# The head of the route stage prepared in the summary stage, and the first tile of the last stage made in the attention stage

## The chip, the core and the metric

The kernel runs on one core of one Trainium2 chip. The metric is the device time of one execution in microseconds (us), and lower is better. The engines are PE (TensorE, with its weight loads as PEld), DVE (VectorE), ACT (ScalarE) and POOL (GpSimd). SP (SyncE) does no arithmetic; it issues nearly all DMA transfers, in the order in which they stand in its program. POOL issues the indirect ones.

## The reference

Two layers of a gated cross-attention model run over x of 32 x 100 rows of 512 floats (3,200 rows, 25 tiles of 128), with a context of 32 x 361 rows. In short:

```
x = x + tanh(g_xattn[0]) * norm(norm(x) + summary(ctx)) * gamma + beta    # summary: scan and mean over 361 rows, two 512x512 projections
x = x + tanh(g_ffn[0])  * moe(norm(x))      # 16 experts, top 2, capacity 256, plus a shared expert of width 704
x = x + tanh(g_xattn[1]) * attend(norm(x), ctx)   # per batch: 100 queries on 361 + 100 keys, width 512
x = x + tanh(g_ffn[1])  * mlp(norm(x))      # block-quantized (32 elements, fp8) inputs and weights, width 2048
```

## The kernel before, in words

The program has five stages, each a block of its own: all engines meet at a barrier before the next stage begins.

1. **Summary** (`summary_phase`, to about 104 us). It streams the whole context through PE, eight times four batches: `crow` has eight buffers, `weigh(t)` weighs one four, and SP loads the fours in order, the four t when PE has finished the four t-2. Then two projections (`fin_ps`) give `sumrow` twice, and `summary`, in three bfloat16 parts.
2. **Route** (`route_phase`, to about 555 us). x is taken in five groups of five tiles; `part(t)` runs on every engine, and part t also computes the shared expert of group t-1. In a part, DVE takes the moments of x, POOL turns them into `rstd`, DVE makes `y`, PE gives the summary rows to it (`give_own`, by the matrix `own`) and DVE adds them from PSUM, then come a second normalization, the gain by `gamma_b`, POOL's sum into x (L605, in two halves of three and two tiles), a third normalization, PE's transposes (L933), their split into `xT` high and low, the logits (L947), the softmax and top 2 (`probs` to `sidx`), and POOL's ten indirect DMAs that scatter the rows to `slots_d` (L618). In part 0 there is no shared expert; in its places (`beside(t, q)`, at q of 2, 6 and 10) DVE makes the low halves of the three shared weights (`gs`, `us`, `ds_`, L703). Their raw values share one buffer, that of `hsT`, so SP loads the next when DVE has finished the one before. SP also clears `slots_d` with four DMAs of 2 MB (`zero_slots`). PE does not begin the shared expert before `raw_lo` is complete.
3. **Expert** (`expert_phase`), which the change doesn't touch.
4. **Attention** (`attention_phase`, about 850 to 1352 us), one batch b after another, with B = 32 and two batches to a projection. In between it quantizes and transposes one tile of `gateT` or `upT` per batch. `send(b)` on SP stores batch b of `x3_d`.
5. **Last** (`mx_phase`, from 1352 us on): 25 tiles. For each, `rows` on DVE and POOL normalizes, quantizes (`mx_scales`, `mx_round`) and scales, ACT and POOL split it into `xb` high and low, a DMA transpose (L1976) makes `xqT`, and PE runs `gate_up` (L2170, 96 matmuls per tile) and `down` (L2184). The next tile's rows are made while PE works.

DVE and the other engines run their own programs in order. `Steps.settle` makes an engine wait for its own earlier results, and `apart` is an empty instruction after a wait. The helpers (L93 to L121, L390 to L405) carry the lines of the functions that many stages call.

## Time and profile before

| what | us |
|---|---|
| median of three runs (2163.94 to 2165.03) | 2165.03 |
| the profiled execution, device time | 2167.38 |
| its span, first to last instruction | 2165.7 |
| route stage, first DMA issue after the barrier | at 104.77 |
| last stage, first DMA issue after the barrier | at 1352.63 |

The span is what the views measure; 1.7 us of the profiled execution's own time lie around it. PE is busy 88% of the span, DVE 67%, POOL 39%, ACT 28%. An idle engine costs time only where it is on the path that sets the end, so what counts is the stretches in which PE waits. In a timeline row, the first number is the start and the second the length in us; for a row with xN it is the length over the N instructions, and a bracket at the end says how long the engine had been idle and what ended that.

### The profile page before, as it was taken

Reading aid. Unit: us, or ns where it says so; the run is one execution under the profiler, and the core shown is the slowest. Engines: PE = TensorE matmul, PEld = TensorE weight load, DVE = VectorE, ACT = ScalarE, POOL = GpSimd, SP = SyncE. Lnnn points to the kernel's source line nnn. Section 1 sums busy time; section 2 is a strip of 40 time slices with the busy share of each in tenths; the row PEclk is TensorE's granted clock in tenths of the full one; section 3 lists DMA queues with packets and bytes.
Section 4 is the critical chain, followed back from the end, with each engine's and each line's share of the span. In section 5 each row is a group of like instructions: output and inputs, shape, how many; then the busy total and the mean of one; then the engine's idle time right before and its main releaser. Section 6 shows DMA issues by size and latency. Waiting matters only on the chain. (4 is left out here: it accounts for less than half of the span.)

```text
span 2165.7 us, 36480 instructions
## 1 busy us (share of the span) xinstructions
PE 1908.3 (88%) x12995; PEld 1159.9 (54%) x13071; DVE 1455.1 (67%) x2571; ACT 605.3 (28%) x1181; POOL 839.8 (39%) x698
## 2 busy tenths in 40 slices
PE   3527889899699982999999998699999999999997
PEld 1213555556477762788877886244444444444443
DVE  1076676672387773787788775577777777777774
ACT  0121231231266651444444442111111111111110
POOL 0054334421123324666666662233333333333332
PEclk7757999999899995999999999899999999999999
DMA  9574322301688855977887771333323332333232
GB/s 310 177 245 140 127 69 87 116 24 51 206 264 274 264 192 136 183 177 162 175 177 165 167 161 43 127 64 73 68 63 73 68 68 63 73 68 68 59 67 49
DMA packets 360953, 278.31 MB, mean 129 GB/s; under 512 B 249415, under 2 KB 278087, under 8 KB 360593
## 3 DMA queue, kind: packets, MB, share of 16 engines
q1 hardware_dynamic: 350704, 255.40, 45.1%
q0 software_dynamic: 10144, 21.53, 3.8%
q8 instruction: 65, 1.06, 0.2%
q14 instruction: 40, 0.32, 0.0%
HBM read 164.32 MB, written 60.34 MB: 104 GB/s over the span
## 5 line engine op out<-in xcount | busy, mean ns | idle before, releaser
L2170 PE MATMUL bank<-gateT,xqT 128*128 128x512 bf16 x1150 | 266.9, 381 | 27.4 <-DMA xqT<-mxb 21.2
L2170 PE MATMUL bank<-upT,xqT 128*128 128x512 bf16 x1200 | 275.3, 379 | 0.0
L2184 PE MATMUL bank<-downT,mhT 128*128 128x512 bf16 x1200 | 269.3, 381 | 6.6 <-DMA mhT<-hb 6.6
L2051 POOL TENSOR_TENSOR hq<-hr,hscale 128x1024 f32<-128x1024 f32 x50 | 95.6, 1912 | 292.8 <-DVE hr L2132 292.8
L2170 PEld LDWEIGHTS bank<-gateT,xqT 128*128 128x128 bf16 x1200 | 117.7, 98 | 168.5 <-DMA xqT<-mxb 21.3
L2184 PEld LDWEIGHTS bank<-downT,mhT 128*128 128x128 bf16 x1200 | 117.9, 98 | 150.2 <-DMA mhT<-hb 7.1
L2170 PEld LDWEIGHTS bank<-upT,xqT 128*128 128x128 bf16 x1200 | 117.4, 98 | 141.7 <-issue 0.2
L2122 DVE TENSOR_TENSOR hraw<-mact,bank 128x512 f32<-128x512 f32 x100 | 68.3, 683 | 128.1 <-ACT mact L2085 128.0
L2085 ACT ACTIVATE mact<-bank 128x512 f32<-128x512 f32 x100 | 59.2, 592 | 317.4 <-PE bank L2170 317.3
L1290 PE MATMUL bank<-xsT,gu 128*128 128x256 bf16 (+1 forms) x1152 | 130.5, 275 | 14.8 <-DVE gu L1205 14.0
L1812 PE MATMUL bank<-xgT,wT 128*128 128x200 bf16 x1536 | 137.0, 252 | 1.3 <-DVE xgT L1650 1.3
L1812 PEld LDWEIGHTS bank<-xgT,wT 128*128 128x128 bf16 x1536 | 133.3, 99 | 8.1 <-issue 6.0
L1290 PEld LDWEIGHTS bank<-xsT,gu 128*128 128x128 bf16 (+1 forms) x1152 | 116.9, 107 | 32.0 <-issue 21.3
L2054 POOL TENSOR_TENSOR hb<-hq,hb 128x1024 bf16<-128x1024 f32 x50 | 106.5, 2129 | 64.6 <-ACT hb L2081 64.6
L1496 POOL TENSOR_TENSOR V<-arow,V 128x512 bf16<-128x512 f32 (+1 forms) x96 | 123.5, 1312 | 19.6 <-ACT V L1566 19.6
L887 PE MATMUL bank<-xT,gs 128*128 128x384 bf16 (+3 forms) x720 | 114.6, 311 | 9.9 <-DVE hs L715 8.9
L887 PE MATMUL bank<-xT,us 128*128 128x384 bf16 (+3 forms) x720 | 109.9, 303 | 0.0
L2081 ACT ACTIVATE hb<-hq 128x1024 bf16<-128x1024 f32 x50 | 52.8, 1055 | 186.3 <-POOL hq L2051 186.3
L903 PE MATMUL bank<-ds_,hsT 128*128 128x512 bf16 (+1 forms) x440 | 102.1, 382 | 1.3 <-issue 0.4
L645 ACT ACTIVATE sg<-bank 128x384 f32<-128x384 f32 (+3 forms) x60 | 26.1, 436 | 265.7 <-PE bank L887 265.7
L887 PEld LDWEIGHTS bank<-xT,gs 128*128 128x128 bf16 (+1 forms) x720 | 71.5, 103 | 48.1 <-issue 15.7
L1093 POOL TENSOR_TENSOR dn<-down_raw,dn 128x1024 bf16<-128x1024 f32 x16 | 34.0, 2127 | 153.9 <-ACT dn L1118 153.9
(248 smaller groups left out, 3595.4 us busy)
## 6 DMA issues: line engine op xcount, KB each, us to landing
crow<-in_ctx SPq DMA_DIRECT2D x32, 512.0 KB, 7.4
arow<-in_ctx SPq DMA_DIRECT2D x32, 512.0 KB, 6.1
gu_raw<-in_L_ffn_w_gate SPq DMA_DIRECT2D x16, 704.0 KB
gu_raw<-in_L_ffn_w_up SPq DMA_DIRECT2D x16, 704.0 KB
slots_d<-zeros SPq DMA_DIRECT2D x4, 2048.0 KB, 13.9
xs<-slots_d SPq DMA_DIRECT2D x16, 512.0 KB, 4.9
...
```

Source lines behind the costliest of these rows:

```text
L887: ins = pe.matmul(bank[2 * (q % 2) + v][0:rows_, 0:tn * P].rearrange("r (t q) -> r t q", q=P), w_[:, w, c, i0:i0 + rows_], xT[:, t0:t0 + t ...
L903: ins = pe.matmul(bank[4 + j % 3][:, :], hT[0:rows_, a, c, j * P:(j + 1) * P], ds_[0:rows_, w, c, :], start=n == 0, stop=n == 17)
L1290: ins = pe.matmul(bank[(k + m) % 2][0:rows, u * CAP:(u + 1) * CAP], gu[k][:, w, u, c, i0:i0 + rows], xsT[k][:, a, c, :], start=n == 0, sto ...
L1496: pool.tensor_tensor(v[0:rows, r, LO, :], rows_of[0:rows, r, :], v[0:rows, r, HI, :], ALU.subtract).then_inc(v_lo, 1)
L1812: ins = pe.matmul(bank[4 + q % 4][:, 0:NB * S], wT[:, h, c, w, (q % DC) * P:(q % DC + 1) * P], xgT[u][:, a, c, :], start=n == 0, stop=n == 11)
L2051: pool.tensor_tensor(blocks(hq[j][:, :]), blocks(hr[:, :]), wide(hscale[:, :], MXB), ALU.mult).then_inc(hdq_done, 1)
L2054: pool.tensor_tensor(hb[j][:, LO, :], hq[j][:, :], hb[j][:, HI, :], ALU.subtract).then_inc(hq_lo, 1)
L2081: act.activation(hb[j][:, HI, :], hq[j][:, :], ACT.Copy).then_inc(hq_hi, 1)
L2085: act.activation(act_g[v][:, :], bank[v][:, :], ACT.Silu).then_inc(silu_done, 1)
L2122: dve.tensor_tensor(hraw[:, v * D:(v + 1) * D], act_g[v][:, :], bank[2 + v][:, :], ALU.mult).then_inc(h_done, 1)
L2170: ins = pe.matmul(bank[2 * u + v][:, :], xqT[k][:, a, c, :], w[:, h, c, i0:i0 + D], start=n == 0, stop=n == 11)
L2184: ins = pe.matmul(bank[6 + k][:, :].rearrange("p (r q) -> p r q", r=4), hT[j][:, a, c, :], downT[:, h, 2 * j + c // 4:16:4, c % 4, :], sta ...
```

## The change

**First part.** The summary stage also does what the head of the route stage did for group 0: it loads `gw`, `gamma_b`, `beta_b` (ahead of the third four of the context) and the first five tiles of x (behind the last four), makes the constants, `own`, `gwT`, the gains, the moments and `rstd` of x, and `y`. The route stage starts at `give_own`, whose last two tiles use banks 0 and 1 and wait for nothing. The three raw shared weights get buffers of their own, SP issues their loads and the four `zero_slots` at once, and DVE makes the low halves in 11 pieces (`AT`).

**Second part.** In the attention stage SP reads rows 0 to 127 of `x3_d` back at b = 26. DVE takes their moments at b = 28, normalizes and finds the block scales at b = 29, and rounds at b = 30; POOL scales and splits at b = 31, ACT makes the high half behind the loop, and SP transposes into `xqT[0]` ahead of the store of the last batch. The last stage begins with PE's `gate_up` on it, and the rows of tile 0 are left out there.

```
--- before.py
+++ after.py
...
+                sp.dma_start(x[:, :, :], x_f.rearrange("(t p) d -> p t d", p=P)[:, 0:GT, :]).then_inc(x_in, 16)
             @block.gpsimd
             def _(pool):
...
+                st.did(pool.memset(g["zeros"][:, :], 0.0))
+                st.did(pool.memset(power[:, :], -0.5))
+                st.did(pool.memset(own[:, :], 1.0))
+                st.did(pool.memset(g["before"][:, :], 1.0))
+                st.did(pool.memset(g["ones"][:, :], 1.0))
+                st.did(pool.memset(g["counts"][:, :, :], 0.0))
+                st.did(pool.iota(iota_i[:, :], pattern=[[1, E]], base=0, channel_multiplier=0))
+                st.settle()
+                st.did(pool.affine_select(out=own[:, :], in_=own[:, :], compare_op=ALU.is_ge, fill=0.0,
+                                          base=0, pattern=[[1, TOK]], channel_multiplier=-S))
+                st.did(pool.tensor_copy(g["iota_f"][:, :], iota_i[:, :]))
...
+                st.did(pool.affine_select(out=g["before"][:, :], in_=g["before"][:, :], compare_op=ALU.is_ge,
+                                          fill=0.0, base=-1, pattern=[[1, P]], channel_multiplier=-1))
...
+                                   base=S - 1, pattern=[[-1, TOK]], channel_multiplier=S).then_inc(made, 1)
+                pool.wait_ge(gb_in, 32)
+                apart(pool)
+                pool.wait_ge(act_tanh, 1)
+                for row in (beta_b, gamma_b):
+                    pool.tensor_scalar(row[:, :], row[:, :], gains[:, 0:1], None, ALU.mult).then_inc(made, 1)
+                pool.wait_ge(stat_done, 1)
+                apart(pool)
+                rsqrt(pool, st, rstd[:, :], mv[:, :, 1], power[:, :], rstd_done)
...
+                        act.wait_ge(gw_ps, 1)
+                        act.activation(gwT[:, HI, :, :], bank[4][:, 0:DC * E].rearrange("p (c e) -> p c e", c=DC),
+                                       ACT.Copy).then_inc(gw_hi, 1)
...
+                dve.wait_ge(gw_hi, 1)
+                dve.tensor_tensor(gwT[:, LO, :, :], bank[4][:, 0:DC * E].rearrange("p (c e) -> p c e", c=DC),
+                                  gwT[:, HI, :, :], ALU.subtract).then_inc(gw_lo, 1)
+                dve.wait_ge(x_in, 16)
+                row_stats(dve, st, lambda j: x[:, j, :], stats, range(GT))
+                row_moments(dve, st, stats, mv, GT, stat_done)
                 for n in range(2):
                     dve.wait_ge(fin_ps, 1 + 2 * n)
                     dve.tensor_tensor(sumrow[:, n, :], bank[6 + n][0:B, :], bias2[:, n, :],
                                       ALU.add).then_inc(fin_dve, 1)
+                    if n == 0:
+                        dve.wait_ge(rstd_done, 1)
+                        for j in range(GT):
+                            dve.tensor_scalar(y[:, j, :], x[:, j, :], mv[:, j, 0:1], rstd[:, j:j + 1],
+                                              ALU.subtract, ALU.mult).then_inc(y_done, 1)
                 dve.wait_ge(fin_dve, 2)
...
+                    if t == 6:
+                        pe.wait_ge(gw_in, 16)
+                        pe.wait_ge(sq_ev, 5)
+                        for c in range(DC):
+                            ins = pe.transpose(bank[4][:, c * E:(c + 1) * E], gw[:, c * P:(c + 1) * P],
+                                               ident[0:E, 0:E])
+                        ins.then_inc(gw_ps, 1)
...
+        def own_bank(t, j):
+
+            return bank[4 + j % 3] if later(t, 1) or j < 3 else bank[j - 3]
+
...
+
+            n, c = i // DC, i % DC
+            if n < 2:
+                return n, [(src[:, c, :], high[:, c, :], low[:, c, :]) for src, (high, low) in raw_parts(n)]
+            (src, (high, low)), (rest, (rest_high, rest_low)) = raw_parts(2)
+            if c < 2:
+                two = slice(2 * c, 2 * c + 2)
+                return n, [(src[:, two, :], high[:, two, :], low[:, two, :])]
+            return n, [(src[:, 4, :], high[:, 4, :], low[:, 4, :]), (rest, rest_high, rest_low)]
+        PIECES = 2 * DC + 3
+
+        AT = {6: (0, 1), 7: (2,), 9: (3,), 10: (4, 5), 12: (6, 7), 13: (8, 9), 14: (10,)}
...
+                    sp.dma_start(raw_parts(n)[0][0], w.rearrange("(c p) i -> p c i", p=P)).then_inc(raw_in[n], 16)
                 whole, rest = raw_parts(2)
-                sp.dma_start(whole[0], ws_down[0:5 * P, :].rearrange("(c p) d -> p c d", p=P)).then_inc(raw_in, 16)
-                sp.dma_start(rest[0], ws_down[5 * P:IS, :]).then_inc(raw_in, 16)
-                for n in range(2, 4):
+                sp.dma_start(whole[0], ws_down[0:5 * P, :].rearrange("(c p) d -> p c d", p=P)).then_inc(raw_in[2], 16)
+                sp.dma_start(rest[0], ws_down[5 * P:IS, :]).then_inc(raw_in[2], 16)
+                for n in range(4):
                     zero_slots(n)
...
+                        if n or later(t, 1):
+                            pool.wait_ge(stat_done, t * 3 + n)
+                            apart(pool)
+                            rsqrt(pool, st, rstd[:, :], mv[:, :, 1], power[:, :], rstd_done)
...
                     if not shares(t):
-                        if q % 4 == 2:
-                            n = q // 4
+                        for i in AT.get(q, ()):
+                            n, parts = raw_piece(i)
                             dve.wait_ge(raw_hi, n + 1)
-                            for src, (high, low) in raw_parts(n):
...
-                    dve.wait_ge(x_in, t * 16 + 16)
-                    row_stats(dve, st, lambda j: x[:, j, :], stats, range(GT))
-                    row_moments(dve, st, stats, mv, GT, stat_done)
                     if later(t, 1):
+                        dve.wait_ge(x_in, t * 16)
+                        row_stats(dve, st, lambda j: x[:, j, :], stats, range(GT))
+                        row_moments(dve, st, stats, mv, GT, stat_done)
                         dve.wait_ge(xT_ps, t * GT)
                         dve.wait_ge(rows_hi, t)
...
+                    if not shares(t):
+                        beside(t, 12)
                     dve.wait_ge(logit_ps, t + 1)
...
+                    if not shares(t):
+                        beside(t, 13)
                     add_shared(t, 0)
...
+                    if not shares(t):
+                        beside(t, 14)
                     for j in range(2, GT):
...
-                            pe.wait_ge(raw_lo, 3)
+                            pe.wait_ge(raw_lo, PIECES)
                         gate_up(t, 0)
...
+                    if b == B - 6:
+                        for k in range(2):
+                            sp.wait_ge(x3_out[k], 16)
+                        apart(sp)
+                        sp.dma_start(row0[:, :], x3_d[0:P, :]).then_inc(row0_in, 16)
+                sp.wait_ge(hi0, 1)
+                apart(sp)
+                sp.wait_ge(lo0, 1)
+                apart(sp)
+                sp.dma_start_transpose(xqT[0][:, :, :, :].rearrange("p h c s -> p (h c) s"),
+                                       xb0[:, :, :].rearrange("p h d -> p (h d)")).then_inc(turned0, 16)
                 send(B - 1)
+                sp.wait_ge(turned0, 16)
                 for k in range(2):
                     sp.wait_ge(x3_out[k], B * 8)
...
+                        rsqrt(pool, st, rstd0[:, :], mv0[:, 1:2], power0[:, :], rstd0_done)
+                    if b == B - 1:
+                        pool.wait_ge(round0, 1)
+                        pool.tensor_tensor(blocks(near0[:, :]), blocks(near0[:, :]), wide(scale0[:, :], MXB),
+                                           ALU.mult).then_inc(dq0, 1)
+                        pool.wait_ge(hi0, 1)
+                        pool.tensor_tensor(xb0[:, LO, :], near0[:, :], xb0[:, HI, :], ALU.subtract).then_inc(lo0, 1)
             @block.scalar
             def _(act):
...
+                act.wait_ge(dq0, 1)
+                act.activation(xb0[:, HI, :], near0[:, :], ACT.Copy).then_inc(hi0, 1)
                 attended_hi(B - 1)
...
+                    if b == B - 4:
+                        dve.wait_ge(row0_in, 16)
+                        st.did(dve.bn_stats(stats0[:, :], row0[:, :]))
+                        st.settle(alone=True)
+                        dve.bn_aggr(mv0[:, :], stats0[:, :]).then_inc(stat0, 1)
+                    if b == B - 3:
+                        dve.wait_ge(rstd0_done, 1)
+                        dve.wait_ge(stat0, 1)
+                        dve.tensor_scalar(row0[:, :], row0[:, :], mv0[:, 0:1], rstd0[:, 0:1],
+                                          ALU.subtract, ALU.mult).then_inc(norm0, 1)
+                        dve.wait_ge(norm0, 1)
+                        mx_scales_by(dve, st, row0[:, :], amax0[:, :], scale0[:, :], inv0[:, :], wleast[:, :])
+                    if b == B - 2:
+                        mx_round(dve, st, row0[:, :], inv0[:, :], near0[:, :], step0[:, :])
+                        dve.tensor_tensor(near0[:, :], near0[:, :], step0[:, :], ALU.subtract).then_inc(round0, 1)
                 attended_lo(B - 1)
...
-                for k in range(2):
-                    load(xin, k, k, xin_in)
-                    load(xres, k, k, xres_in)
+                load(xin, 1, 1, xin_in)
...
-                turn_rows(0, 0)
                 load_down(HI)
-                sp.wait_ge(xn_done, 1)
                 load(xin, 2, 0, xin_in)
+                for k in range(2):
+                    load(xres, k, k, xres_in)
...
                 def part(t, k):
-                    pe.wait_ge(xT_in[k], dma_count(t, k))
+                    if later(t, 1):
+                        pe.wait_ge(xT_in[k], row_count(t, k))
```

The order of SP's DMAs at the head of the route stage, before:

```order
L508 DMA gw<-in_L_ffn_gate_w 16x512
L509 DMA x<-in_x 128x5x512
L511 DMA gamma_b<-in_L_xattn_gamma 128x512
L511 DMA beta_b<-in_L_xattn_beta 128x512
L522 DMA hsT<-in_L_ffn_ws_gate 128x4x704
L516 DMA slots_d<-zeros 128x16x512
L522 DMA hsT<-in_L_ffn_ws_up 128x4x704
L516 DMA slots_d<-zeros 128x16x512
L528 DMA hsT<-in_L_ffn_ws_down 128x5x512
L529 DMA hsT<-in_L_ffn_ws_down 64x512
L516 DMA slots_d<-zeros 128x16x512 x2
L542 DMA x_d<-x 128x5x512
```

and with the change:

```order
L253 DMA x<-in_x 128x5x512
L226 UNCONDITIONAL_BRANCH
L584 UNCONDITIONAL_BRANCH
L592 DMA raw<-in_L_ffn_ws_gate 128x4x704
L592 DMA raw<-in_L_ffn_ws_up 128x4x704
L594 DMA raw<-in_L_ffn_ws_down 128x5x512
L595 DMA raw<-in_L_ffn_ws_down 64x512
L588 DMA slots_d<-zeros 128x16x512 x4
L608 DMA x_d<-x 128x5x512
L611 DMA x<-in_x 128x5x512
```

The first four loads are in the summary stage now (there the load of x is the row ahead of the branches), `hsT` has become `raw`, and the four clears stand together, behind the three weights and ahead of the first store of x (`x_d<-x`).

DVE in group 0 of the route stage, before, from the second normalization on:

```order
L721 TENSOR_SCALAR y<-y,mv,rstd 128x512 x5
L776 TENSOR_TENSOR y<-y,gamma_b 128x1536
L776 TENSOR_TENSOR y<-y,gamma_b 128x1024
L703 TENSOR_TENSOR us<-hsT,us 128x2816
L390 BN_STATS stats<-x 128x6 x5
L397 BN_AGGR mv<-stats 128x2 x4
L398 BN_AGGR mv<-stats 128x2
L721 TENSOR_SCALAR y<-x,mv,rstd 128x512 x5
L703 TENSOR_TENSOR ds_<-hsT,ds_ 128x2560
L703 TENSOR_TENSOR ds_<-hsT,ds_ 64x512
L794 TENSOR_TENSOR xT<-bank,xT 128x512 x5
L798 TENSOR_REDUCE nmax<-bank 128x5
```

and with the change, the same place:

```order
L798 TENSOR_TENSOR y<-y,gamma_b 128x1536
L798 TENSOR_TENSOR y<-y,gamma_b 128x1024
L729 TENSOR_TENSOR gs<-raw,gs 128x704 x2
L457 BN_STATS stats<-x 128x6 x3
L729 TENSOR_TENSOR gs<-raw,gs 128x704
L457 BN_STATS stats<-x 128x6 x2
L464 BN_AGGR mv<-stats 128x2 x4
L465 BN_AGGR mv<-stats 128x2
L729 TENSOR_TENSOR gs<-raw,gs 128x704
L746 TENSOR_SCALAR y<-x,mv,rstd 128x512 x5
L729 TENSOR_TENSOR us<-raw,us 128x704 x2
L816 TENSOR_TENSOR xT<-bank,xT 128x512 x5
```

The low halves of `us` and `ds_` (L703) have become pieces (L729): two ahead of the moments of x's first three tiles, one within these moments, one behind them, two on either side of the `xT` rows; of the remaining three two stand between `counts` and `hit`, and one behind `sidx`. The low half of `gs` (128x2816) stood ahead of the first of the rows shown of before and is not there any more.

SP at the seam of the attention and the last stage, before:

```order
L1432 DMA x_d<-xrow 100x512
L1425 DMA_TRANSPOSE KT<-V 128x8x128 x2
L1425 DMA_TRANSPOSE KT<-V 128x8x112
L1432 DMA x_d<-xrow 100x512 x4
L1390 UNCONDITIONAL_BRANCH
L1964 UNCONDITIONAL_BRANCH
L1967 DMA mxin<-x_d 128x512
L1967 DMA mxres<-x_d 128x512
L1967 DMA mxin<-x_d 128x512
L1967 DMA mxres<-x_d 128x512
L1976 DMA_TRANSPOSE xqT<-mxb 128x8x128
```

and with the change:

```order
L1452 DMA_TRANSPOSE KT<-V 128x8x128 x2
L1452 DMA_TRANSPOSE KT<-V 128x8x112
L1459 DMA x_d<-xrow 100x512
L1452 DMA_TRANSPOSE KT<-V 128x8x128 x2
L1452 DMA_TRANSPOSE KT<-V 128x8x112
L1459 DMA x_d<-xrow 100x512 x3
L1502 DMA_TRANSPOSE xqT<-xb 128x8x128
L1459 DMA x_d<-xrow 100x512
L1417 UNCONDITIONAL_BRANCH
L2035 UNCONDITIONAL_BRANCH
L2038 DMA mxin<-x_d 128x512
L2071 DMA downT<-down_d 128x8192
```

The transpose into `xqT` stands ahead of the last store of attention, and the last stage starts with a load of tile 1's rows (`mxin`), the weights (`downT`) and no transpose; the one for tile 1 is its first.

## Rows read from the trace of the kernel before

**Rows 1.** The page, part 4: share of the span on the chain that ended last.
```profile
PE 34%; DVE 2%; POOL 1%; DMA 0%; issue 0%; ACT 0%; POOLq 0%; DVEq 0%; SPq 0%
```

**Rows 2.** Timeline, head of the route stage: start us, length us, engine, line, operation.
```profile
104.77 0.31 SPq L508 DMA_DIRECT2D gw<-in_L_ffn_gate_w  x1
...
113.90 4.01 PE L875 MATMUL bank<-summary,own 32*128 32x512 bf16 x9 [6.83 <-POOL own L566]
...
123.98 6.57 DVE L703 TENSOR_TENSOR gs<-hsT,gs 128x2816 bf16<-128x2816 f32 x1
130.47 3.05 DVE L390 BATCH_NORM_STATS2 stats<-y 128x6 f32<-128x512 f32 x5
...
135.80 2.37 DVE L721 TENSOR_SCALAR y<-y,mv,rstd 128x512 f32<-128x512 f32 x5 [1.73 <-POOL rstd L405]
...
138.21 2.90 DVE L776 TENSOR_TENSOR y<-y,gamma_b 128x1536 f32<-128x1536 f32 x2
...
155.54 4.53 PE L933 MATMUL bank<-ident,y 128*128 128x128 f32 x20 [32.20 <-DVE y L721]
...
165.40 0.24 DVE L798 TENSOR_REDUCE nmax<-bank 128x5 f32<-128x80 f32 x1 [0.65 <-PE bank L947]
...
167.32 0.92 DVE L803 TENSOR_TENSOR probs<-probs,rsum 128x80 f32<-128x80 f32 x1
...
173.67 0.17 DVE L856 TENSOR_TENSOR sidx<-slot,over 128x10 uint32<-128x10 f32 x1
...
174.86 1.27 POOL L618 DMA_INDIRECT slots_d<-rows,sidx  x1 [6.72 <-issue]
...
187.67 0.27 POOL L403 TENSOR_SCALAR rstd<-mv 128x5 f32<-128x5 f32 x1
```

**Rows 3.** Timeline, attention's end and the last stage's start.
```profile
1348.05 0.75 DVE L1727 SCALAR_TENSOR_TENSOR xrow<-bank,grinv,xrow 100x512 f32<-100x512 f32 x1 [2.90 <-PE bank L1873]
...
1352.63 0.38 SPq L1967 DMA_DIRECT2D mxin<-x_d  x1
...
1355.37 0.69 DVE L2107 BATCH_NORM_STATS2 mstats<-mxin 128x6 f32<-128x512 f32 x1 [6.58 <-DMA mxin<-x_d]
...
1365.69 1.24 SPq L1976 DMA_TRANSPOSE xqT<-mxb  x1
...
1369.20 4.61 PE L2170 MATMUL bank<-gateT,xqT 128*128 128x512 bf16 x11 [21.19 <-DMA xqT<-mxb]
...
1373.64 2.75 PE L2170 MATMUL bank<-upT,xqT 128*128 128x512 bf16 x12
```

**Rows 4.** Line L605, all its instructions: ns, shortest, median, longest.
```profile
L605 POOL TENSOR_TENSOR x<-y,x x10: 2607/3422/5188, 140.0 to 452.2; 128x1536 f32<-128x1536 f32 x5, 128x1024 f32<-128x1024 f32 x5
```

**Rows 5.** Timeline, DVE, second group of the route stage.
```profile
241.22 3.68 DVE L803 TENSOR_TENSOR probs<-probs,rsum 128x80 f32<-128x80 f32 x1
```

**Rows 6.** Timeline, POOL, the same place.
```profile
239.76 5.03 POOL L608 TENSOR_TENSOR rows<-y,rows 128x2560 bf16<-128x2560 f32 x1 [12.63 <-ACT rows L673]
```

**Rows 7.** Stretches of the summary stage: us, busy by engine, PEclk, DMA share, GB/s.
```profile
20.00:40.00 20.00, 7.28 (x36) 2.03 (x40) 0.47 (x1) 0.74 (x2) 0.00 (x0) 0.63 1.05 339
60.00:85.00 25.00, 13.37 (x100) 6.94 (x100) 0.00 (x0) 6.26 (x14) 0.00 (x0) 0.83 0.92 288
```

**Rows 8.** Timeline, end of the summary stage.
```profile
95.56 0.68 DVE L308 TENSOR_TENSOR sumrow<-bank,bias 32x512 f32<-32x512 f32 x1 [65.53 <-PE bank L382]
...
100.75 0.68 DVE L308 TENSOR_TENSOR sumrow<-bank,bias 32x512 f32<-32x512 f32 x1 [4.51 <-PE bank L382]
```

**Rows 9.** DMA over 104 to 156 us in 40 slices.
```profile
GB/s 6 60 131 397 406 219 339 404 413 386 387 389 385 240 2 0 0 0 0 0 0 63 349 377 298 380 383 385 387 107 0 0 0 0 87 328 279 256 369 387
```

**Rows 10.** Stretches of the attention stage's last batches, columns as in rows 7.
```profile
1302.30:1314.00 11.70, 11.70 (x112) 8.46 (x111) 11.05 (x23) 5.42 (x12) 7.62 (x8) 1.00 0.28 58
1322.00:1332.00 10.00, 10.00 (x105) 7.77 (x103) 7.38 (x19) 3.11 (x8) 2.32 (x2) 1.00 0.01 2
1332.00:1342.00 10.00, 9.07 (x104) 7.14 (x103) 4.37 (x11) 2.77 (x7) 2.31 (x2) 1.00 0.08 22
```

206 lines of the change are left out of this document (87 added, 119 removed).

## The prediction

> **What bounds the kernel now.** I read the page's chain first: 34% of the span is PE's own work on it and all else is 3% [rows 1]. It reaches back only to 1352.57 us, so what lies before a barrier has to be asked by stage. I then listed, stage by stage, who waited longest for whom, and read the timelines around PE's longest waits. Two stand out, both at the head of a stage. In the route stage, from 104.77 us, PE waits 32.2 us at one stroke for DVE's rows, before its first transposes [rows 2]; PE has given 15 small products by then and does nothing on the shared expert. Everything later in that stage runs one group behind another, so what counts is when group 1 can start. At the head of the last stage PE stands still for 21.2 us [rows 3]: from the first issue at 1352.63 to the first product at 1369.20 a load, the moments, the quantizing, the scaling, the splitting and a DMA transpose of tile 0 follow one another, with nothing beside them.
>
> In the summary stage the DMA engines are full to 85 us [rows 7], so the context stream sets its pace, and DVE is almost idle: 65.53 us before the first `sumrow`, 4.51 us between the two [rows 8]. In attention PE is the full one (11.7 of 11.7, 10 of 10 us), but around 1302 to 1314 DVE is too, at 11.05 of 11.70 us; from 1322 on it has 2.6 us in ten free, then 5.6 [rows 10].
>
> **Price in the summary stage.** The queue gets 32 + 2 x 256 KB ahead of the third four of the context: 0.557 MB at 339 or 288 GB/s [rows 7] is 1.6 to 1.9 us, and since the stream has no gap it shifts the whole stage; I take **+1.7**. If the four-step ring of buffers had slack it would be 0; if the 128-fold reading of one 2 KB row went at half the rate, 3.4. The tiles of x (1.31 MB) stand behind the last four and land about 4.6 us after the stream's end at 85 + 1.7, at 91.3. Their moments take as long as those of y: 130.47 to 135.80 is 5.3 us with POOL's `rstd` [rows 2], of which DVE holds 3.6. DVE is done at 94.9, and the first `sumrow` is due at 95.56 + 1.7 = 97.3: cover of 2.4 us, and what x is later than that is paid in full. `y` takes 2.37 us in the 4.51 us hole between the two `sumrow` [rows 2, 8]: free. POOL's constants lie in the first 20 us, where at worst DVE's few rows on `wcol` wait for POOL; the context stream is the slower then, with its engines full [rows 7].
>
> **The route stage.** I lay out group 0 anew, in us from the stage's start, beside before (104.77 taken off) [rows 2].
> - PE's 15 products go at 4.01 / 9 = 0.446 each: 6.7. The last addition follows at 7.5 (before 19.2, at `gs`).
> - Moments and `rstd` 5.3, normalizing 2.37, `gamma` 2.90 in two instructions of 3/5 and 2/5: 18.1.
> - POOL's L605 takes 3.42 and 2.61 us for its halves [rows 4]. The low halves are now pieces. A piece of 704 elements costs, at the rate of `gamma` (2.90 us for 2,560), 0.80 us, one of 1,024 costs 1.16. But a DVE instruction with both operands in SBUF stands still while POOL works: `probs` took 3.68 us, to 244.9, while POOL's L608 ran to 244.79 [rows 5, 6]; the same instruction took 0.92 in group 0 [rows 2]. So I let DVE's pieces and POOL's long sums exclude one another. POOL's first half 18.1 to 21.5; two pieces to 23.1; POOL's second to 25.7; the third piece to 26.5; moments of the last two tiles (1.2), the rest of that chain (5.3 - 3.05 = 2.3, the fourth piece inside it): 30.0. Third normalization: 32.4 (before, transposes at 50.8).
> - PE's transposes 4.53, then ACT and DVE on the last tile 1.2: 38.1, with pieces five and six hidden under them. Pieces seven and eight: 39.7, and `nmax` stands there (before 60.6: 21 us gained so far).
> - Now something is given back. L608 starts about when `nmax` does [rows 6], at 39.8, and holds `probs` to 44.8; `probs` ends at 45.0 (before 63.5). From there to `sidx` it is 5.43 us [rows 2], plus two pieces of 1.16, less 0.4 of the wait for PE's ranks that they cover: 52.3, against 68.9.
>
> That is **-16.6**. The scatter starts 1.19 us behind `sidx` and ten of them take 12.8 us (174.86 to 187.67) [rows 2]; then POOL makes group 1's `rstd`, DVE its `y`, and PE goes on. PE's own start on the shared expert waits for the eleventh piece, about 53.5, ahead of that, so the shift by 16.6 goes through to the stage's end. Bounds: if every piece met a POOL sum at its start (three more meetings of about 1.2 us, half a part of L605), -13; if none did, the pieces would end 3.2 us sooner and `probs` 3.4 more, -23. I take the middle reckoning, because the one row that shows such a meeting shows a whole wait.
>
> The Trainium skill says the same as a rule ("SBUF - State Buffer", section "Who interferes with whom"): a VectorE instruction with two SBUF inputs and a GpSimd instruction that reads SBUF hold a shared port in turns, and whoever issues first keeps it to its end. By it the stage gains 16.6; by bare durations of rows, 23. The 3.68 us row agrees.
>
> Behind SP's queue stand 4.2 MB of weights, 8.4 MB of clears, the store of x and its reload, 15.2 MB. At the 385 GB/s of the full slices [rows 9] the weights and clears are through by 35 us, the store, issued at 32.4, by about 40, and group 1's x is in at 46. It is needed at 53.5, and costs nothing before 62.7, since `rstd` waits for POOL's scatters until 66 anyway.
>
> **The attention stage.** Moments of `row0` (b = 28) fall where DVE is full: as in the last stage, 0.69 for one and 1.0 with the aggregate [rows 3]; PE's `output` waits for DVE's `oT` right behind: +0.9. Normalizing and scales (b = 29) are about 1.8 us and the rounding (b = 30) 3.1, in stretches with 2.6 and 5.6 us of idle DVE [rows 10]; I take +0.1 and 0. Sum **+1.0**, with 0 below (all hidden) and 5.8 above (all on the path). SP's transpose waits for POOL's and ACT's halves; they stand ahead of DVE's last `add`, which starts at 1348.05 and ends at 1348.8 [rows 3]; by the lengths of POOL's and ACT's operations they are ready some 5 us before. The transpose's 3.5 us to PE's start (1365.69 to 1369.20) [rows 3] fit in front of the barrier.
>
> **The last stage.** PE may start with the stage: 1369.20 - 1352.63, less 0.3 for PE's own start: **-16.3**. What follows (`rows` of tile 1, the low half of `downT`) hangs on PE's first product as before and moves along; tile 1's load lands 2.7 us after its issue (1352.63 to 1355.37), and DVE wants it only after PE's first 7 us.
>
> PE ran its first 11 products in 4.61 us after 21 us of rest, the next 12 in 2.75 [rows 3]: 2.1 us of slow clock (half the full 2.4 GHz). Now the rest before it is some 5 us. I leave the 2.1 us in, since PE rests across the barrier still, and keep them as a gain in the range. The Trainium skill ("TensorE: Matmul & The Clock Gate", Part 1) says that the gate follows how busy PE was recently; by it the shorter rest may keep the clock, and the sum would be 2.1 us lower.
>
> **Sum.** 1.7 - 16.6 + 1.0 - 16.3 = -30.2 us. The profiled execution took 2167.38 us, 2.35 above the median of the runs shown, so 2137.2 on its own scale and 2165.03 - 30.2 = **2134.8** as a median.
>
> **Rivals.**
> - *Both gains, more in the route stage* (no meetings of DVE and POOL, clock kept): -37 to -39, 2127. For it: the meetings I lay out are my reckoning, only one is a row. Chance 0.05.
> - *The route gain is lost*: something other than the scatter sets group 1, for instance x, which comes behind the four clears. Then -16.3 + 2.7, 2151. Against it: 16 us of margin. 0.05.
> - *The last stage's gain is lost*: tile 0 isn't ready, and the last store of attention, which stands behind it on SP, is held. From 1348.8 on each us of lateness costs one; at 15 us late 2150. Against it: 5.5 us of margin and a nearly idle POOL. 0.05.
> - *Within 0.2%*: both of these together. 0.01.
> - *Slower*: the queue of 15.2 MB at the head of the route stage. If x of group 1 lands after 62.7 us each us costs one; the kernel gets slower once it lands after 62.7 + 30.2 = 93, that is if the queue moves less than 163 GB/s. The loaded slices show 219 to 413 [rows 9]; at 150 GB/s it would land at 101, 8 us above before: 2173. 0.02.
> - *The forecast*, 2130 to 2141: 0.82.
>
> **How the numbers follow.** 0.2% (4.3 us) is about what a measurement of this kernel can tell from no change. Faster takes all but the last two cases before the forecast: 0.97; same 0.01; slower 0.02. The range goes from 2129 (route -19, clock kept) to 2142 (route -13, attention +3, summary +3), and leaves out some 2 in 10 with the tails.
>
> **What would show it.** Right: PE's first `give_own` within 1 us of the route stage's first issue; `sidx` near 52 and the first scatter near 53.5 us from it; `probs` of group 0 ending with POOL's L608; the summary stage longer by 1 to 3 us; PE's first product in the last stage within 1 us of the first issue; `output` of batch 28 about 1 us late. Wrong: DVE's moments of group 1 released by DMA later than 62 us; the first `sumrow` waiting for x's moments; SP's `xqT` transpose after 1346 on the old scale; a gap on PE at tile 1.

## The result and the profile after

The changed kernel took 2136.56 us (median of four runs, 2133.55 to 2138.77), the kernel before 2164.49 beside it: a ratio of 0.9869, 95% interval 0.9853 to 0.9885, or 27.9 us less where 30.2 were forecast. Measured a second time it gave 2137.13 against 2164.91, again 0.9869 (0.9849 to 0.9889). The time lies in the forecast's range, 1.8 us above the 2134.8 that the sum gave. The parts came out less well: added up as the runs size them they make 25.1 us, and 2.8 more were measured. The profiled execution spans 2134.6 us.

The page's chain again speaks only of the last stage, as in [rows 1]:

```profile
PE 34%; DVE 2%; POOL 0%; issue 0%; DMA 0%; ACT 0%; POOLq 0%; DVEq 0%; SPq 0%
```

The timeline of the changed kernel's summary stage (start, duration, engine, line, operation, what the engine waited for) answers [rows 8]:

```profile
84.79 5.07 PE L394 MATMUL bank<-crow,wcol 128*32 128x512 f32 x24 [3.63 <-DMA crow<-in_ctx]
87.61 3.07 DVE L457 BATCH_NORM_STATS2 stats<-x 128x6 f32<-128x512 f32 x5 [5.86 <-DMA x<-in_x]
95.22 0.68 DVE L363 TENSOR_TENSOR sumrow<-bank,bias 32x512 f32<-32x512 f32 x1 [4.00 <-PE bank L449]
95.83 2.35 DVE L368 TENSOR_SCALAR y<-x,mv,rstd 128x512 f32<-128x512 f32 x5
100.41 0.68 DVE L363 TENSOR_TENSOR sumrow<-bank,bias 32x512 f32<-32x512 f32 x1 [2.23 <-PE bank L449]
```

x lands at 87.6, 3.7 us sooner than laid out (91.3), its moments end well ahead of the first `sumrow`, and `y` fits in the hole between the two. The timeline of the route stage's head, from the first issue at 104.33, answers [rows 2, 5, 6]:

```profile
104.33 0.37 SPq L592 DMA_DIRECT2D raw<-in_L_ffn_ws_gate  x1
104.38 6.55 PE L897 MATMUL bank<-summary,own 32*128 32x512 bf16 x15 [4.00 <-PEq L159]
121.28 4.33 POOL L640 TENSOR_TENSOR x<-y,x 128x1536 f32<-128x1536 f32 x1 [4.28 <-DVE y L798]
122.25 4.11 DVE L729 TENSOR_TENSOR gs<-raw,gs 128x704 bf16<-128x704 f32 x1
125.58 2.98 POOL L640 TENSOR_TENSOR x<-y,x 128x1024 f32<-128x1024 f32 x1
126.28 3.02 DVE L729 TENSOR_TENSOR gs<-raw,gs 128x704 bf16<-128x704 f32 x1
129.23 1.87 DVE L457 BATCH_NORM_STATS2 stats<-x 128x6 f32<-128x512 f32 x3
135.81 2.37 DVE L746 TENSOR_SCALAR y<-x,mv,rstd 128x512 f32<-128x512 f32 x5 [1.41 <-POOL rstd L472]
145.65 0.23 DVE L822 TENSOR_REDUCE nmax<-bank 128x5 f32<-128x80 f32 x1
145.71 5.02 POOL L643 TENSOR_TENSOR rows<-y,rows 128x2560 bf16<-128x2560 f32 x1 [9.93 <-ACT rows L703]
147.56 3.27 DVE L827 TENSOR_TENSOR probs<-probs,rsum 128x80 f32<-128x80 f32 x1
158.02 0.17 DVE L882 TENSOR_TENSOR sidx<-slot,over 128x10 uint32<-128x10 f32 x1
159.22 1.31 POOL L653 DMA_INDIRECT slots_d<-rows,sidx  x1 [8.49 <-issue]
```

PE starts with the stage, and the first scatter is at 54.89 us instead of 70.09. Two things bear on what follows. Two of DVE's pieces take 4.11 and 3.02 us beside POOL's two sums, and the moments behind them start only at 129.23. `probs` meets POOL's L643 (145.71 to 150.73) and ends with it. It had met the same sum in the kernel before, for a shorter time: there the 0.92 us of [rows 2] end at 168.24, and POOL's L608 at 168.14:

```profile
163.10 5.04 POOL L608 TENSOR_TENSOR rows<-y,rows 128x2560 bf16<-128x2560 f32 x1 [10.02 <-ACT rows L673]
```

The head of the last stage answers [rows 3]:

```profile
1338.27 0.37 SPq L2038 DMA_DIRECT2D mxin<-x_d  x1
1338.52 4.22 PE L2232 MATMUL bank<-gateT,xqT 128*128 128x512 bf16 x11 [4.96 <-PEq L172]
```

The 21.19 us of standing are gone: PE is 0.25 us behind the first issue. Since single executions differ by some us, I cut the profiled execution of every kernel at the same six events, each read from a row of its timeline (the first issue of a stage on SP's queue, the first scatter on POOL). The label is the one under which a kernel stands below.

| kernel | summary | to first scatter | rest of route | expert | attention | last | span |
|---|---|---|---|---|---|---|---|
| before | 104.77 | 70.09 | 387.51 | 253.32 | 536.94 | 813.07 | 2165.7 |
| changed | 104.33 | 54.89 | 389.63 | 253.36 | 536.06 | 796.33 | 2134.6 |
| changed, again | 105.01 | 54.88 | 389.70 | 252.67 | 536.75 | 796.29 | 2135.3 |
| head only | 110.44 | 54.89 | 389.60 | 253.10 | 533.94 | 812.33 | 2154.3 |
| last only | 104.25 | 69.90 | 387.41 | 253.30 | 536.30 | 796.74 | 2147.9 |
| pieces apart | 106.47 | 47.25 | 389.59 | 255.02 | 537.02 | 796.95 | 2132.3 |
| rows early | 107.29 | 44.43 | 389.65 | 252.90 | 535.60 | 797.03 | 2126.9 |
| rows behind | 102.76 | 54.27 | 390.09 | 253.42 | 536.25 | 796.71 | 2133.5 |
| rows tripled | 109.25 | 54.90 | 389.61 | 253.39 | 536.11 | 796.44 | 2139.7 |
| tile 0 in gaps | 105.32 | 54.91 | 388.24 | 254.00 | 534.41 | 795.72 | 2132.6 |
| all | 106.15 | 44.45 | 389.65 | 253.25 | 533.78 | 795.62 | 2122.9 |
| all, behind | 103.08 | 44.84 | 390.49 | 253.01 | 533.71 | 795.77 | 2120.9 |
| clears twice | 106.47 | 63.45 | 391.92 | 252.80 | 535.77 | 797.19 | 2147.6 |

A column says what one profile can't: the way to the first scatter is 54.88 to 54.91 us in the five kernels in which its code and the loads ahead of it are the changed kernel's or only tripled, while the summary stage, with the same code and the same loads, lies between 104.33 and 110.44 us in eight kernels. Each kernel has one profile, so a column shows the scatter of executions only across kernels.

### The profile page after: what moved, and what is told of

It reads as the page before. It is cut to its first block and busy times, and to the rows that moved or that the text cites. A ratio compares the mean times of both kernels' runs of the same rounds, so it can differ in the third digit from the quotient of the medians.

```text
span 2134.6 us, 36464 instructions
## 1 busy us (share of the span) xinstructions
PE 1906.9 (89%) x12995; PEld 1160.7 (54%) x13071; DVE 1462.8 (69%) x2579; ACT 606.5 (28%) x1181; POOL 839.2 (39%) x699
## 5 line engine op out<-in xcount | busy, mean ns | idle before, releaser
L1310 PEld LDWEIGHTS bank<-xsT,gu 128*128 128x128 bf16 (+1 forms) x1152 | 116.7, 107 | 31.6 <-issue 21.3
L2123 POOL TENSOR_TENSOR hb<-hq,hb 128x1024 bf16<-128x1024 f32 x50 | 106.4, 2129 | 64.8 <-ACT hb L2147 64.8
L1536 POOL TENSOR_TENSOR V<-arow,V 128x512 bf16<-128x512 f32 (+1 forms) x96 | 123.7, 1314 | 18.1 <-ACT V L1616 18.1
L909 PEld LDWEIGHTS bank<-xT,gs 128*128 128x128 bf16 (+1 forms) x720 | 71.5, 103 | 49.1 <-issue 14.5
```

Of the source, the lines that this page charges most:

```text
L909: ins = pe.matmul(bank[2 * (q % 2) + v][0:rows_, 0:tn * P].rearrange("r (t q) -> r t q", q=P), w_[:, w, c, i0:i0 + rows_], xT[:, t0:t0 + t ...
L1310: ins = pe.matmul(bank[(k + m) % 2][0:rows, u * CAP:(u + 1) * CAP], gu[k][:, w, u, c, i0:i0 + rows], xsT[k][:, a, c, :], start=n == 0, sto ...
L1536: pool.tensor_tensor(v[0:rows, r, LO, :], rows_of[0:rows, r, :], v[0:rows, r, HI, :], ALU.subtract).then_inc(v_lo, 1)
L2123: pool.tensor_tensor(hb[j][:, LO, :], hq[j][:, :], hb[j][:, HI, :], ALU.subtract).then_inc(hq_lo, 1)
```

## The experiments

### Each half by itself, and the whole again

The first kernel has the diff's parts in the summary and the route stage, the second those in attention and the last stage; the third is the changed kernel itself.

> Only the first part of the change: the head of the route stage is prepared in the summary stage, the last stage begins as before. Theory: the two parts add up. The first scatter stands at 159.2 us as in the changed kernel (174.9 before), some 2 us of that are given back by group 5, so the expert stage begins 13.5 us sooner, attention takes what it takes without tile 0's work (533.4 us before), and the last stage 813 us: time 2164.5 - 13.5 = 2151. It also prices tile 0's work in attention, put at +1.0 us in the prediction: attention here against 532.6 us in the changed kernel; if the work costs what was predicted, attention is 531.6 here; if it costs nothing, 532.5 to 533.5. Rival: the parts are not independent (the shift moves attention against its DMA or the clock), then the time is more than 3 us off 2151.

> Only the second part: tile 0 of the last stage is made in the last batches of attention, the summary and the route stage are as before. Theory: PE's first product stands within 0.5 us of the last stage's first issue, which takes 16.3 to 16.7 us off that stage, and attention is 533.4 + 0 to 1.0 us: time 2164.5 - 16 = 2148.5 (2147.5 to 2149.5). The summary stage has none of the new loads here: if these cost 1.7 us, as predicted, the route stage begins 1.7 us sooner here than in kernels that have them; if the stream takes them in, at the same 104.3 to 104.8 us. Rival: the gain of the last stage needs the earlier start of the whole program (it doesn't stand alone), then 2155 or more.

> The changed kernel once more, since the two halves alone gave 9.9 and 13.5 us, 23.4 together, where the whole gave 27.9. Theory A: the parts add up, and the first measurement was some us on the good side: 2163.7 to 2164.5 less 23.4 to 25, that is 2139 to 2141. Theory B (the two parts help each other): again 2136.5 or less. In the profile the first PE product of the last four of the context tells the summary stage's price: 84.6 and 84.8 in kernels without the loads, 84.8, 87.8, 87.9 and 91.0 in four with them; theory A expects 86 to 91.

Measured beside 2163.66 us of before: the head only 2153.75 (ratio 0.9948, 0.9933 to 0.9963), the last only 2150.12 (0.9932, 0.9916 to 0.9948). That is -9.9 and -13.5, 3.6 and 2.5 short of what I expected of them. For the first, the profiled execution (2156.01 us) has the longest summary stage of all, 110.44 us, while its way to the scatter is that of the changed kernel. One profile doesn't explain the median of six executions, though, and for the second the table shows no cause. The two together make -23.4, the whole -27.9 and, again, -27.8. Theory A (the first measurement of the whole was lucky, and again it takes 2139 to 2141) fell: none of the four new runs is above 2138.99. But the intervals of the halves reach from -8.0 to -14.5 and from -11.3 to -18.2 us, so B (the halves help each other) isn't shown either, and no column of the table shows such a help.

### The summary stage: what do the early loads cost?

The edits are shown shortened. In the tripled kernel the four extra copies go to a tile that nobody reads, and POOL waits for them too.

```
 rows behind: the two broadcast loads stand behind the last four of ctx, ahead of x
-                        for dst, src in ((gamma_b, gamma), (beta_b, beta)):   # ahead of the third four
+                for dst, src in ((gamma_b, gamma), (beta_b, beta)):           # behind the last four
 rows tripled: beside them, ahead of the third four
+                        for k in range(4):
+                            sp.dma_start(more[:, k, :], (gamma, beta)[k % 2]... .to_broadcast([P, D]))
```

> The changed kernel with the broadcast loads of gamma and beta (512 KB) queued behind the last four of the context, ahead of x, instead of ahead of the third four. Theory (their bytes ahead of the context shift the whole stage by some 3 us on average): the first product of the last four stands at 84.5 to 85.5 as in kernels without the loads, the route stage begins at 104 to 105, x is in 2 to 3 us behind it at 90 and its moments still end ahead of the first sumrow: 2.5 to 3 us faster than the changed kernel measured beside it. Rival (the price is not in these bytes, but the executions scatter by themselves): the last four stands anywhere between 84.5 and 91 here too, and the time is that of the changed kernel within 1 us.

> The changed kernel with gamma and beta each loaded three times ahead of the third four (the four extra copies go to a tile that nobody reads), 1.05 MB more in the queue. Price by bytes, at the 324 to 341 GB/s of the summary stage: 3.1 us more than the changed kernel. If a 128-fold reading of one 2 KB row goes slower than the context's rows, more: twice that, 6 us. Rival (the ring of buffers has slack and takes such loads in): 0 to 1 us.

In the timelines of the kernels with the rows behind and the rows tripled, PE's first product on the last four of the context stands at:

```profile
83.96 4.33 PE L394 MATMUL bank<-crow,wcol 128*32 128x512 f32 x24 [3.69 <-DMA crow<-in_ctx]
```

```profile
89.68 5.09 PE L399 MATMUL bank<-crow,wcol 128*32 128x512 f32 x24 [3.99 <-DMA crow<-in_ctx]
```

The stage takes 102.76 and 103.08 us in the two kernels with the loads behind, 104.77 and 104.25 without them, 104.33 to 110.44 (mean 106.4) in the eight with them ahead, and 109.25 with them tripled (one profile). Tripling added 1.05 MB and 2.8 us to that mean, close to the 3.1 by bytes; in the time 4.3 us (2141.46 against 2137.13). So more loads in that place do cost something, and the rival of slack in the ring is out. The 1.9 us of the means fit a price by bytes, but they rest on two profiles without the loads and eight with them that scatter by 6 us. Moving them gave the stage 3.5 us by the means, more than any price by bytes, but the kernel took 2139.05 (2135.24 to 2142.15), no gain: neither the theory nor the rival. From the first to the second group's scatter it is 81.75 us there against 80.0, but the whole rest of the route stage is only 0.5 us longer. Where the gain of the profile goes in the time, and why the stage is some 1.6 us shorter still than without any loads, stays open.

### DVE's pieces and POOL's sums in group 0

Of the second edit only the order of the pieces and ACT's part are shown; DVE also reports the third normalization tile by tile for it.

```
 pieces apart
-        AT = {6: (0, 1), 7: (2,), 9: (3,), 10: (4, 5), 12: (6, 7), 13: (8, 9), 14: (10,)}
+        AT = {10: (0, 1), 14: (2, 3, 4, 5, 6, 7, 8, 9, 10)}
 rows early: AT = {14: all eleven}, and on ACT for group 0, ahead of the five xT copies
+                            for j in range(GT):
+                                act.wait_ge(xn_done, j + 1)
+                                ins = act.activation(rows[:, j, HI, :], y[:, j, :], ACT.Copy)
+                            ins.then_inc(rows_hi, 1)
```

> The changed kernel with DVE's eleven low-half pieces of group 0 put where POOL has no sum: two behind the third normalization, nine behind sidx, none beside L640 nor while PE ranks. Theory (a DVE instruction with two SBUF operands and a POOL sum exclude one another): the two pieces that took 7.05 us beside L640 take 0.85 each elsewhere; the moments of x end at 129.9 to 130.3 instead of 133.6, nmax comes at 141 instead of 145.65, probs still ends with POOL's low halves (L643) at 147, and the first scatter stands at 153.5 to 154.5 instead of 159.2: 5 us sooner. PE has 7 us of waiting behind its first shared products, so the nine pieces behind sidx cost nothing: time 2136.5 - 5 = 2131.5. Rival (the pieces are slow wherever they stand, or POOL's sums are slow by themselves): the pieces take as long at their new place, or L640 still takes until 128.6 and the moments with it; the scatter moves by 1.5 us at most, or the nine pieces delay group 2's rows and the time stays at 2135 to 2137.

> As the kernel with the pieces apart, all eleven behind sidx, and in group 0 ACT casts the rows to their high halves tile by tile behind the third normalization instead of behind the five xT copies, so POOL's low halves (L643, 5.0 us) run while PE transposes and end before probs. Theory of exclusion: probs takes 0.9 us instead of 3.3, since POOL is at rest by then; the first scatter stands 5 + 3 = 8 us sooner than in the changed kernel, at 150.5 to 151.5: time 2128.5 if all of it goes through. From about 4 us of shift on the shift may stop short: eleven pieces (9.6 us) stand between sidx and group 2's moments on DVE, and x of group 2 has to be in. Rival (probs slow for another reason, for instance its own broadcast operand): probs still takes 3.3 us with POOL idle, and the scatter is 5 us sooner as in the other kernel.

The timeline of the kernel with the pieces apart (its route stage begins at 106.47):

```profile
122.23 4.33 POOL L640 TENSOR_TENSOR x<-y,x 128x1536 f32<-128x1536 f32 x1 [4.28 <-DVE y L798]
126.53 2.34 POOL L640 TENSOR_TENSOR x<-y,x 128x1024 f32<-128x1024 f32 x1
126.60 1.88 DVE L457 BATCH_NORM_STATS2 stats<-x 128x6 f32<-128x512 f32 x3 [3.31 <-POOL x L640]
134.74 1.68 DVE L729 TENSOR_TENSOR gs<-raw,gs 128x704 bf16<-128x704 f32 x2
141.98 5.02 POOL L643 TENSOR_TENSOR rows<-y,rows 128x2560 bf16<-128x2560 f32 x1 [9.56 <-ACT rows L703]
143.43 3.67 DVE L827 TENSOR_TENSOR probs<-probs,rsum 128x80 f32<-128x80 f32 x1
153.72 1.72 POOL L653 DMA_INDIRECT slots_d<-rows,sidx  x1 [6.71 <-issue]
158.65 1.97 POOL L653 DMA_INDIRECT slots_d<-rows,sidx  x1 [0.30 <-issue]
```

The same two pieces take 1.68 us with POOL at rest. `bn_stats`, with one operand, starts beside POOL's second sum and takes its usual 1.88. POOL's second sum takes 2.34 us, without a piece of DVE's ahead of it, and took 2.98 in the changed kernel. The first scatter is at 47.25, 7.6 us sooner than in the changed kernel where 5 were expected: the pieces ahead of `nmax` are gone as well, and so are the two behind `counts` (2.35 us), where DVE now waits only 0.41 us for PE's ranks. Measured was 2131.38 us (0.9847, 0.9831 to 0.9862). With the rows early (stage from 107.29):

```profile
137.82 5.06 POOL L643 TENSOR_TENSOR rows<-y,rows 128x2560 bf16<-128x2560 f32 x1 [3.40 <-ACT rows L700]
144.85 0.24 DVE L834 TENSOR_TENSOR probs<-probs,rsum 128x80 f32<-128x80 f32 x1
151.72 1.72 POOL L653 DMA_INDIRECT slots_d<-rows,sidx  x1 [8.84 <-issue]
```

POOL is done at 142.88, and `probs`, behind it, takes 0.24 us, less even than the 0.92 of [rows 2]: of the 3.67 and 3.27 us all but this was waiting. The first scatter comes at 44.43, 10.5 us sooner than in the changed kernel; 2128.90 us (0.9835, 0.9816 to 0.9854). The rival that `probs` is slow by itself is out. In the time the two kernels are 5.2 and 7.7 us below the changed one's first measurement, less than the 7.6 and 10.5 us of the scatter. The rest of the route stage keeps its length in both (389.59 and 389.65), so the missing 2.5 and 2.8 us aren't lost there; where they go isn't shown. A price was new: POOL's scatter issues take up to 1.97 us instead of 0.97 while DVE works off the pieces behind `sidx`.

### Tile 0's work in attention

The edit in short; "..." stands for the same statements in both places.

```
-                    if b == B - 4: ...stats0...    if b == B - 3: ...normalize, scales...
-                    if b == B - 2: mx_round(...)                    # behind tile_rounded and tile_blocks
+                        if t == GR - 1: first_tile(q)               # in project_lo: q = 0 stats, 1 mv, 4 normalize, 5 scales
+                        if b == B - 2: mx_round(...)                # ahead of tile_rounded(b + 1)
```

> The changed kernel with the same work on tile 0 at other places of DVE's order in attention: moments, normalization and scales of row0 one by one between the qT and nkT low halves of batch 29, where DVE waits 0.66 us each time, and the rounding of batch 30 ahead of the rounding of the weight tile, so that POOL's sums on that tile start behind it. By PE's own clock the work costs 2.36 us in the changed kernel (from PE's output of batch 25 to the stage's end 108.82 us, 106.46 without it): 0.88 at batch 28, 0.35 at 29, 1.03 at 30. Theory (DVE reaches oT late, because it is full at 28 and held by POOL at 30): PE's stretch falls to 106.5 to 107.0, and the time by 1.9 to 2.3 us. Rival (the cost is in SP's transpose or in the store of tile 0 and not in DVE): the stretch stays above 108.5.

Here PE's own rows measure the price, free of what the stage's beginning does. Its output of batch 24 (the expectation calls it 25) and SP's first issue of the last stage (1352.63, 1338.27 and 1336.88) are 106.46 us apart in the kernel before, 108.82 in the changed one and 106.58 in this. PE's rows on `output` in the kernel before (batch 24):

```profile
1246.17 2.76 PE L1873 MATMUL bank<-wT,oT 128*100 128x512 bf16 x12
```

in the changed kernel (batches 24, 28 and 30), with DVE's and POOL's on batch 30's rounding:

```profile
1229.45 2.76 PE L1940 MATMUL bank<-wT,oT 128*100 128x512 bf16 x12
1291.36 2.76 PE L1940 MATMUL bank<-wT,oT 128*100 128x512 bf16 x12 [0.86 <-issue]
1317.59 1.65 POOL L1554 TENSOR_TENSOR awq<-awq,awsrc 128x512 f32<-128x512 f32 x1 [8.61 <-DVE awq L1730]
1318.14 1.38 DVE L116 TENSOR_SCALAR step<-near 128x512 uint32<-128x512 uint32 x1
1319.55 1.16 DVE L119 TENSOR_SCALAR step<-step 128x512 f32<-128x512 f32 x1
1322.75 2.76 PE L1940 MATMUL bank<-wT,oT 128*100 128x512 bf16 x12 [0.86 <-issue]
```

and in this one (batch 24, DVE's rounding, output of batch 30):

```profile
1230.30 2.76 PE L1947 MATMUL bank<-wT,oT 128*100 128x512 bf16 x12
1317.17 0.43 DVE L116 TENSOR_SCALAR step<-near 128x512 uint32<-128x512 uint32 x1
1317.63 0.43 DVE L119 TENSOR_SCALAR step<-step 128x512 f32<-128x512 f32 x1
1321.35 2.76 PE L1947 MATMUL bank<-wT,oT 128*100 128x512 bf16 x12
```

The same DVE work at other places costs 0.12 us instead of 2.36. The time fell to 2134.58 against 2137.13 beside it, what the theory gives, though their runs overlap (2131.38 to 2138.60 and 2135.62 to 2138.99); the proof is in PE's rows, not in the time. The rival (SP's transpose or the store, both still there) is out by the rows.

### SP's queue at the head of the route stage

POOL's wait for the clears ahead of the first scatter is raised to all eight.

```
                 for n in range(4):
                     zero_slots(n)
+                sp.wait_ge(slots_zero, 64)
+                for n in range(4):
+                    zero_slots(n)
```

> The changed kernel with the four clears of the slots made a second time behind the first (8.4 MB more ahead of the store of x and its reload; SP waits for the first four, so the order of writes is kept). Theory (16 us of margin on SP's queue): the second clears are issued some 36 us behind the stage's first issue and end at 58 to 59; the first scatter, which waits for them, comes at 59 instead of 54.9; x of group 2 lands at 66 to 70, and DVE's moments of it end 0 to 3 us behind the scatters. The stage gets 4 to 7 us longer for 22 us of transfers more. Rival (the transfers were on the path already, as if there were no margin): 20 us longer.

The timeline of the kernel with the clears made twice (its route stage begins at 106.47):

```profile
110.26 47.56 SPq L588 DMA_DIRECT2D slots_d<-zeros  x8
169.92 1.27 POOL L656 DMA_INDIRECT slots_d<-rows,sidx  x1 [17.68 <-DMA slots_d<-zeros]
181.91 3.07 DVE L457 BATCH_NORM_STATS2 stats<-x 128x6 f32<-128x512 f32 x5 [21.02 <-DMA x<-in_x]
185.70 0.25 POOL L470 TENSOR_SCALAR rstd<-mv 128x5 f32<-128x5 f32 x1 [2.99 <-DVE mv L465]
```

and of the changed kernel, the load of x of the next group and the same `rstd`:

```profile
143.96 0.38 SPq L611 DMA_DIRECT2D x<-in_x  x1
172.06 0.29 POOL L470 TENSOR_SCALAR rstd<-mv 128x5 f32<-128x5 f32 x1
```

For some 25 us of issues more (47.56 against 22.17) the first scatter comes 8.6 us later and the route stage is 10.9 us longer (455.37 against 444.52 us); the span is 12 to 13 us longer, of which 1.5 to 2.1 us are a longer summary stage (one run, 2149.28 us). So there was margin, and the transfers were not on the path. How much can be read from x of the next group: in the changed kernel it lands 6.3 us behind its issue, 46 us into the stage, where the prediction had it, and here at 75.4, 29.4 us later; the `rstd` that waits for it comes 11.5 us later (79.2 against 67.7). The difference, some 18 us, was free, where the prediction had 16. My 4 to 7 us were too few because the second clears were through at 63, not 58 to 59, and x came at 75, beyond the 66 to 70 expected.

### All of it together

> The kernel with the rows early (2128.9 us) together with tile 0's work in DVE's gaps in attention. Theory (the gains are on different stretches of the path and add): first scatter 44.4 us behind the route stage's first issue, PE's last stretch of attention 106.6 us; 2128.9 - 2.3 = 2126.6, with the scatter of 2 us between executions that all kernels show. Rival (what is won in one stage is given back by attention's wait for its first rows of context, 16 to 19 us of DMA): 2129 or more.

> As the kernel with all of it, with gamma and beta queued behind the last four of the context, and with three of the eleven pieces taken from behind sidx: two behind the third normalization, one behind nmax, where DVE waits 1.8 and 1.5 us. Theory: the route stage begins 1.5 to 3 us sooner (at 103 to 105); the ten scatters, which took 14.9 us beside eleven pieces of DVE and 12.8 in the kernel before, take 14.3; in all 2 to 3 us below the kernel with all of it, 2124. Rival: the pieces behind the third normalization hold POOL's low halves (L643) up until probs is due and cost 0.5 to 1 us again, and the start of the route stage is worth 1 us or less in the time, as in the kernel where it alone was moved: 2126 to 2128.

With the rows early and tile 0 in the gaps: 2124.95 us against 2163.72, ratio 0.9821 (0.9797 to 0.9844), 12 us below the changed kernel. The rows are those of the two kernels it joins: the first scatter at 44.45, and 106.54 us from PE's output of batch 24 to the last stage. So the gains of different stages did add up, by the rows; in the time it is 4.0 us below the rows early, where 2.3 were expected. With the loads behind and three pieces moved as well: 2124.71 (0.9814, 0.9789 to 0.9839). That is the number the theory gave, but the kernel that it was to beat by 2 to 3 us stands 1.7 us below its own forecast, so these edits show no gain of their own. The rival had said so, though it named 2126 to 2128. In the profiles the summary stage is 3.1 us shorter, and the way between the first two groups' scatters is 1.1 us longer.

## Why the prediction was right, and where its steps were not

- **Summary stage, +1.7.** Right as far as it can be told: +1.9 by the mean of eight profiles against two, and 2.8 more in the one with 1.05 MB more. The profiled execution of the changed kernel (-0.44) would have said the contrary. The first `sumrow` waited for PE and never for x.
- **Route stage, laid out anew, -16.6 to the first scatter.** Measured -15.2. Up to `gamma` each event stands within 0.2 us of the layout. The step that failed is "POOL's first half 18.1 to 21.5; two pieces to 23.1; POOL's second to 25.7". Between POOL's sums only one piece went, not two. By the rows of the two engines, POOL's first sum ends at 21.3 us and the first piece 0.75 us behind it; POOL's second sum, issued at 21.25, has stood for that time (2.98 us, against 2.34 with no piece there); the second piece, issued at 21.95, stands until POOL is done at 24.2 and ends at 25.0. The moments of the first three tiles stand behind it and so start at 24.9, where the layout hid them under POOL's second sum; the third normalization starts 1.5 us late, and all the rest is shifted by that. The mechanism was right, and the rival by bare durations (-23) wrong for this kernel. It was a price of the order of the work: with the pieces and ACT's rows at other places the way is 44.4 us, 25.7 less than before. The Trainium skill ("SBUF — State Buffer", section "Who interferes with whom") says that the order of issue decides who blocks, and these rows agree: POOL's second sum was issued 0.70 us ahead of the second piece. I let both pieces go ahead of it. Nor was the 0.92 us of `probs` in group 0 its free length, as I read it: alone it takes 0.24.
- **"The shift by 16.6 goes through to the stage's end."** The shift went through less 2.1 us: from the first scatter to the expert stage 387.5 us in the two kernels without the first part, and 389.6 to 389.7 in seven with it (388.2 to 391.9 in the other four). It goes with PE's clock. The groups come in longer and shorter ones, as these windows between scatters show (window, its length, busy times of PE, PEld, DVE, ACT and POOL, granted clock, DMA share, GB/s), before:

```profile
174.86:254.10 79.24, 66.22 (x444) 40.23 (x445) 53.27 (x120) 18.77 (x44) 31.21 (x20) 0.91 0.26 90
254.10:331.83 77.73, 70.04 (x475) 42.07 (x476) 54.81 (x122) 18.76 (x44) 31.00 (x20) 0.98 0.31 102
331.83:411.01 79.18, 72.62 (x474) 42.69 (x475) 52.97 (x122) 18.65 (x44) 31.01 (x20) 0.94 0.27 93
```

and after:

```profile
159.22:239.22 80.00, 66.92 (x441) 40.72 (x444) 53.37 (x121) 18.79 (x44) 31.28 (x20) 0.90 0.25 83
239.22:318.28 79.06, 71.32 (x475) 42.58 (x476) 54.69 (x122) 18.79 (x44) 30.99 (x21) 0.96 0.30 101
318.28:396.03 77.75, 70.05 (x474) 42.28 (x475) 54.68 (x122) 18.80 (x44) 31.01 (x20) 0.98 0.28 94
```

  In these two kernels a group at a mean clock of 0.98 takes 77.7 us, one at 0.94 to 0.96 takes 79.1 to 79.2, with the same instructions; PE is busy for 1.3 to 2.6 us more in the longer ones. The changed kernel has two of the longer kind behind the first, before has one, which makes 1.4 us; the other 0.8 are in the first group (80.00 against 79.24). That the clock sets the length, and not the other way round, is my reading and was not tried, nor was what starts the groups on the one kind or the other. It isn't fixed by the code of the stage either: the kernel with tile 0 in the gaps has the changed kernel's route stage, and there it is 80.05, 77.81, 76.26 and 80.54 us between scatters and 388.24 in all. So the term is 2.1 us in the profiles of seven kernels and 0.8 in this one.
- **Attention, +1.0.** Mis-sized: 2.36. Batch 28 cost the 0.9 I gave it (0.88), batch 29 0.35 instead of 0.1, and batch 30, costed at 0, 1.03. There I counted DVE's idle time, not who else worked: POOL's sums on the weight tile held two `tensor_scalar` of 0.43 us to 1.38 and 1.16. I had confined the exclusion to instructions with two operands in SBUF; the same section of the Trainium skill ("SBUF — State Buffer", "Who interferes with whom") says that a `tensor_scalar` can also take the shared port, and these rows agree.
- **Last stage, -16.3.** Right to the tenth: 812.7 us (mean of the two kernels that begin it as before) to 796.4 (mean of the eleven others). I left PE's slow start in, rightly. The windows of PE in the changed kernel, with busy time, clock, DMA share and GB/s:

```profile
1338.50:1342.50 4.00, 3.98 (x11) 0.57 0.78 303
1342.50:1346.50 4.00, 4.00 (x21) 1.00 0.94 391
```

  After 5 us of rest the first eleven products go at the lower level, 1.2 GHz, for most of the first four us (0.57 on the mean), and take 4.22 us (4.61 before); the next go at 2.4. The Trainium skill ("TensorE: Matmul & The Clock Gate", Part 1) says that the gate follows how busy PE was recently, and for that I had kept a gain of 2.1 us in the range. The trace shows the lower level after the short rest too, and a gain of 0.4.
- **The sum.** By these sizes it is 1.9 - 15.2 + 2.1 + 2.4 - 16.3 = -25.1 us, against -27.9 and -27.8 measured. All four errors of mine lie on one side (0.2, 1.4, 2.1 and 1.4 us too hopeful); the 2.8 us that bring the time back near the forecast have no place that the runs show, and the -25.1 lies just within the interval of the ratio (-24.9 to -31.8). That the total came out within 2.3 us of the forecast is therefore in part luck. The spans differ by 31.1, more than the medians, and the column shows from where: the kernel before was profiled with a long attention stage, 536.94 us, where the other kernels whose PE isn't held there take 533.7 to 534.4.
- **The rivals.** Neither gain was lost. More in the route stage was to be had, but by another order of the work. The slower case (SP's queue) needed more than the 8.4 MB that the last experiment added.
